# Order of two transfers, and the size of one GELU, in a graph-network layer

**Profiler page.** How to read it: one execution, slowest core, us unless ns; L and a number is a source line. 1 busy time by engine, 2 the same in 40 slices (tenths; PEclk the granted TensorE clock), 3 DMA queues, 4 the chain that set the end, 5 groups by cost and what they waited for, 6 DMA issues and landing times.

```text
span 850.3 us, 25478 instructions
## 1 busy us (share of the span) xinstructions
PE 740.6 (87%) x10916; PEld 567.9 (67%) x10916; DVE 674.8 (79%) x811; ACT 581.4 (68%) x518; POOL 472.8 (56%) x832
## 2 busy tenths in 40 slices
PE   4688998888989989998899989888998888988995
PEld 3566776666767667776677766666776666766774
DVE  5868987669768879787789868878788779767994
ACT  4467776667657767676677767766677677656874
POOL 5665554655446655556655546665456655456612
PEclk8789999899989999999999999999899999999998
DMA  6666556565456674575665555775466565465640
GB/s 188 145 153 145 136 128 140 119 161 118 104 119 161 162 158 114 110 165 122 159 141 142 126 136 125 163 162 128 96 158 147 135 165 129 95 140 137 138 98 13
DMA packets 176304, 114.38 MB, mean 135 GB/s; under 512 B 54848, under 2 KB 165440, under 8 KB 176192
## 3 DMA queue, kind: packets, MB, share of 16 engines
q1 hardware_dynamic: 176192, 112.75, 57.2%
HBM read 81.27 MB, written 31.46 MB: 133 GB/s over the span
## 4 chain that ended last, share of the span: by engine, by line
PE 38%; DMA 22%; DVE 16%; issue 12%; POOL 7%; ACT 3%; SPq 2%; POOLq 0%
DMA xin<-in_xw 21%; PE up L737 15%; PE msg L759 14%; DVE z L616 11%; POOL ab_hl L328 4%; PE p L700 3%; POOL ab_hl L326 2%; ACT ab L460 2%; PE p L701 2%; PE p L776 2%; PE p L775 2%; DVE hpre L589 1%; SPq L231 1%; PE p L768 1%; DVE stats L595 1%
## 5 line engine op out<-in xcount | busy, mean ns | idle before, releaser
L616 DVE TENSOR_TENSOR z<-up,rwa 128x1024 f32<-128x1024 f32 x512 | 603.9, 1218 | 150.2 <-PE up L737 147.8
L493 ACT ACTIVATE g<-z 128x2048 f32<-128x2048 f32 x256 | 491.8, 1921 | 135.7 <-DVE z L616 135.1
L737 PE MATMUL up<-gmov,lsta 114*128 114x512 f32 x1024 | 319.0, 434 | 10.3 <-DMA lsta<-store_s 7.9
L759 PE MATMUL msg<-g,wsel 128*32 128x129 f32 x8192 | 291.3, 285 | 0.1
L759 PEld LDWEIGHTS msg<-g,wsel 128*32 128x32 f32 x8192 | 218.2, 113 | 51.1 <-issue 34.7
L737 PEld LDWEIGHTS up<-gmov,lsta 114*128 114x128 f32 x1024 | 186.2, 202 | 85.1 <-issue 61.6
L400 POOL TENSOR_TENSOR vpe<-mv,eps 128x2 f32<-128x2 f32 x32 | 6.3, 198 | 188.8 <-DVE mv L599 188.8
L700 PE MATMUL p<-xin,w1c 128*128 128x256 f32 x64 | 26.2, 497 | 85.5 <-DMA xin<-in_xw 79.0
L700 PEld LDWEIGHTS p<-xin,w1c 128*128 128x128 f32 x64 | 11.2, 220 | 98.1 <-issue 91.4
L453 ACT ACTIVATE abT<-p,be1c_col 128x256 f32<-128x256 f32 x32 | 15.2, 474 | 73.0 <-PE p L701 72.9
L376 POOL TENSOR_TENSOR wsel<-xin,const 128x512 f32<-128x512 f32 x32 | 35.6, 1114 | 45.0 <-PE msg L759 44.7
(11 more groups left out here) (107 smaller groups left out, 722.2 us busy)
## 6 DMA issues: line engine op xcount, KB each, us to landing
gmov<-store_ab SPq DMA_DIRECT2D x64, 512.0 KB, 5.7
xin<-in_xw SPq DMA_DIRECT2D x32, 576.0 KB, 6.1
store_ab<-ab_hl SPq DMA_DIRECT2D x32, 512.0 KB, 3.7
gmov<-store_ab SPq DMA_DIRECT2D x64, 256.0 KB, 6.6
store_s<-s_hl SPq DMA_DIRECT2D x32, 256.0 KB, 4.0
lsta<-store_s SPq DMA_DIRECT2D x128, 64.0 KB
out_x<-outs SPq DMA_DIRECT2D x32, 128.0 KB, 6.7
store_r<-rT SPq DMA_DIRECT2D x32, 64.0 KB, 1.8
```

Of the source, the lines that this page charges most:

```text
L493: nc.scalar.activation(g[:, s:s + 2, :, 0:D].rearrange("q s t f -> q (s t) f"), z[:, s:s + 2].rearrange("q s t f -> q (s t) f"), ACT.Gelu) ...
L616: nc.vector.tensor_tensor(z[:, u % Z_RING], up[k.unit(u) % U_RING][:], rv.unsqueeze(2).to_broadcast([128, TILES, D]), ALU.mult).then_inc(z ...
L737: last = nc.tensor.matmul(up[n % U_RING][:, 4 * par:4 * par + 4, :].rearrange("q t f -> q (t f)"), selector[:, h], gmov[pair][0:K_ROWS, 2 ...
L759: last = nc.tensor.matmul(msg[32 * c:32 * c + 32, 0:D + 1], ws[:, at0:at0 + 32], g[:, u % Z_RING, tile, 0:D + 1], start=(u % 8 == 0 and tl ...
```

**Starting point.**

| | before |
|---|---|
| median of 3 runs | 849.8 us |
| the profiled execution: time, span | 852.51 us, 850.3 us |
| mean granted TensorE clock | 0.945 |
| busy: PE, PEld | 740.6 us (87%), 567.9 us (67%) |
| busy: DVE, ACT, POOL | 674.8 us (79%), 581.4 us (68%), 472.8 us (56%) |
| DMA queue | 57.2% of the 16 engines' span |
| PE idle, and clock, in 415.6 to 418.2 us | all of 2.6 us, 1.00 |
| PE idle, and clock, in 418.2 to 423.1 us | 0.0 us, 0.65 |
| PE idle, and clock, in 423.1 to 438.0 us | 0.0 us, 1.00 |

**Reference program.**

```python
def _mlp(x, W1, b1, g, beta, W2, b2):
    h = x @ W1 + b1
    mu = jnp.mean(h, axis=-1, keepdims=True)
    var = jnp.var(h, axis=-1, keepdims=True)
    h = (h - mu) * jax.lax.rsqrt(var + LN_EPS) * g + beta
    h = jax.nn.gelu(h, approximate=False)
    return h @ W2 + b2

edge_feat = jnp.concatenate([ei, ej], axis=-1)        # (128, 64, 64, 256)
edge_out = _mlp(edge_feat, We1, be1, ge, bge, We2, be2)
w = adjacency * (1.0 - jnp.eye(n))
messages = jnp.einsum('bij,bijd->bid', w, edge_out)
node_input = jnp.concatenate([slots, messages], axis=-1)
return slots + _mlp(node_input, Wn1, bn1, gn, bgn, Wn2, bn2)
```

**Patch.** SyncE issues the load of x for quad k+3 ahead of the store of the split products of quad k+2. On ScalarE, each batch's GELU is two instructions of 1024 columns, each waiting for its own unit, and the second one signals the batch.

```diff
@@ sync, iteration(k)
                     load_s(k + 1, 0)
+                if (k + 3).exists():
+                    load_x(k + 3)
                 if (k + 2).exists():
                     store_products(k + 2)
-                if (k + 3).exists():
-                    load_x(k + 3)
@@ scalar
             def edge_gelu(k, b):
 
-                act.wait_ge(z_done, k.unit_count(2 * b + 1))
-                s = 2 * b % Z_RING
-                nc.scalar.activation(g[:, s:s + 2, :, 0:D].rearrange("q s t f -> q (s t) f"),
-                                     z[:, s:s + 2].rearrange("q s t f -> q (s t) f"), ACT.Gelu).then_inc(g_done, 1)
+                for u in (2 * b, 2 * b + 1):
+                    act.wait_ge(z_done, k.unit_count(u))
+                    last = nc.scalar.activation(g[:, u % Z_RING, :, 0:D], z[:, u % Z_RING], ACT.Gelu)
+                last.then_inc(g_done, 1)
```

**Effect.** New time over old: 0.8748, so faster.

The changed kernel takes 745.69 us, the median of 4 runs (741.74 to 747.02), against 850.72 us for the kernel before over its 4 runs: a ratio of 0.8748, 95% interval 0.8685 to 0.8811. The forecast was 774 us within 750 to 804, so the direction was right and the gain, 105 us, larger than the range allowed. Ratios and intervals leave out the few executions of a kernel that took over 1.5% longer than its fastest at a lower granted clock, so a ratio can differ a little from that of the medians.

The account below looks back on a forecast made before the run. TensorE, busy for about 90% of the steady stretch, was taken to set the pace. 850 - 79 for x gave 771 us; with up to 25 us off for the clock and 5 to 30 us back for VectorE, 774 us, between 750 and 804.

Parts of the forecast that it names:

- up to 25 us: TensorE's clock, 0.65 just after a wait for x: if such drops go too, up to 25 us more go.
- the part counted as zero: ScalarE's GELU in halves: each batch complete about 0.8 us earlier, counted as no gain.
- The wait for x goes: TensorE before the feature products of L700: x issued 5.3 us earlier per quad, nearly all of 79.0 us goes.
- VectorE has little slack; I give back 5 to 30 us for that: VectorE, with 675 us of work: TensorE will wait more often for scaled units, costing 5 to 30 us.
- The price of the GELU: Halves of an estimated 1.04 to 1.09 us: ScalarE gets 40 to 69 us more, at most 650 us busy.
- The strongest way to the other side: Extra ScalarE time delays its copies: 69 us on the path, x still late, about 865 us; slower given 0.03.

**Why the prediction was wrong by more than its range, though right in direction.**

The main cause of the measured outcome (850.7 to 745.7 us) is the load of x that no longer queues behind a store which waits for GpSimd. With the order of the two transfers changed alone the kernel took 759.8 us, ratio 0.891 (0.8826 to 0.8993), of the full change's 0.8748 (0.8685 to 0.8811). TensorE's wait for x, 79.0 us before, is 0.3 us after the full change. A kernel that kept the old order and loaded x one quad earlier into a fifth slot took 764.7 us (0.8974), so it is x's lateness that cost the time, and not a collision of the two transfers.

**Where the range was left.** The forecast took off 79 us for x and up to 25 us for the clock, counted the GELU in halves as zero and gave 5 to 30 us back for VectorE. The order alone stayed inside its 750 to 804 us. What took the kernel below 750 us is the part counted as zero: with the GELU in halves as well, the profiled execution lost a further 8.9 us of TensorE's idle time (46.4 to 37.5) and 9.4 us of its busy time (714.3 to 704.9).

**The wait for x goes: right.** The forecast took 79.0 us of TensorE's waiting off the path: the queue could be 5.3 us per quad earlier, where 2.5 us were needed (2.7 us for each of the 29 waits). The queue now issues x 3.9 to 5.9 us ahead of the store, and 78.7 us of the wait went. TensorE's idle time fell by 72.2 us in all (109.7 to 37.5), since other waits grew by 6.5 us.

**The GELU in halves, "I count that as zero": this step failed.** Alone it took 831.5 us, ratio 0.9749 (0.9672 to 0.9825). There the copy of the node products, which stands behind a GELU in ScalarE's order, starts 0.40 us earlier and leads through the split and the store to x; TensorE's wait for x fell from 79.0 to 66.7 us, 0.42 us for each of 29 waits. On top of the new order it is worth about 14 us (759.8 to 745.7 us), and there it acts elsewhere. With only one GELU per quad in halves, the one ahead of the copy of `rT` (the transposed reciprocal deviations), 32 of 256, the kernel took 746.9 us: that copy starts 1.04 instead of 1.57 us after TensorE's transpose, the queue comes sooner past its store to the reloads of the first layer's operands, and TensorE's waits at the first unit of a quad fell from 18.5 to 10.9 us. The forecast asked what a batch that completes 0.8 us earlier does for TensorE's weighted sums, which did not wait for it (0.2 us in all after the change), and not what it does for the small copies that stand behind the GELU. The Trainium skill, "Perfetto Trace Analysis", section "Optimizing Scalar/DVE Operations", says that where ScalarE or VectorE is not saturated but causes bubbles on other engines, breaking up instructions may let work complete sooner; the run with the one GELU in halves agrees, with ScalarE busy for 77% of the span and those 7.6 us less of TensorE's waiting.

**The clock: counted as "up to 25 us", it measured 35.7.** No working stood behind the 25 us. With the order alone it was 26.3 us (740.6 to 714.3 us of busy time), so the bound was nearly right for that part, and the rest came with the GELU. In the kernel before, after one wait for x, 0.65 of full speed was granted over 4.9 us. This is a mean of both levels: in the weighted sum there the granted clock was 0.50, 1.2 GHz (length, then busy us of PE, PEld, DVE, ACT, POOL, then granted clock, DMA share, GB/s):

```profile
419.40:421.10 1.70, 1.70 (x32) 1.25 (x28) 0.00 (x0) 0.68 (x2) 0.00 (x0) 0.50 1.03 235
```

After the change the clock is 1.00, 2.4 GHz, from 60 to 700 us. That this comes from the idle stretches themselves was shown by making TensorE wait about 2 us per quad for VectorE in the changed kernel, with the transfers left as they were: 827.7 us, with 56.3 us more idle time and 25.5 us more busy time at a clock of 0.96. The Trainium skill, "Perfetto Trace Analysis", section "Matmul Optimizations", says that the matmul engine scales its power with its utilization, so that matmuls should run back to back. The trace agrees in part: 1.00 where they do, and 0.64 or 0.65 behind some of the gaps, but 1.00 behind others.

**"VectorE has little slack; I give back 5 to 30 us for that": wrong in its mechanism.** After the change VectorE is busy for 597.6 of 640 us in the steady stretch, 93%, and no wait of TensorE's matmuls names its scaled units; VectorE still waits 40.7 us for TensorE. Its 674.7 us of work fit under TensorE's 704.9, and three PSUM buffers let it lag; that the buffers are what makes room is an argument, as no run changed their number. Something did come back, 7.7 us of waits at the first unit of a quad (2.2 to 9.9 us), but with the order alone, where these waits are 18.5 us, the chain of one of them runs over the reload of `gmov` (the split products, read back for the first layer), with VectorE idle. That this lies within the 5 to 30 us is luck.

With the give-back left out and the clock's 25 us in full, the forecast's terms give 850 - 79 - 25 = 746 us, close to the measured 745.7; that would be luck too. The profiled executions have 850.3 - 78.7 - 35.7 + 6.5 = 742.4 us: the clock gave 10.7 us more than the 25, and other waits took 6.5 us back.

**The price of the GELU: over-sized.** 40 to 69 us more of ScalarE's time were forecast from the instructions' lengths. The record of one grew as forecast, 2 x 1060 against 1921 ns, 199 ns for each extra instruction, but the engine's busy time grew only from 581.4 to 602.2 us, 81 ns each (105 ns against the 575.4 us of the order alone), since neighbours overlap: two halves in a row take 2.01 us together. The Trainium skill, "Perfetto Trace Analysis", gives in the section "Optimizing Scalar/DVE Operations" an overhead of about 93 ns for ScalarE on SBUF as engine-busy time, with the profiled latency about twice that; the traces have 81 to 105 and 199 ns. It cost nothing here, as ScalarE was not the bound.

**The strongest way to the other side** was that this extra time delays ScalarE's copies and puts 69 us on the path. The opposite took place: the copies of the node products and of `rT` came earlier.

What stays open: where the rest of the 21 us of the GELU alone comes from. With only the GELU ahead of the copy of the node products in halves the kernel took 839.5 us, 0.9861 (0.9779 to 0.9943), between none and all of it, and x's wait lost 9.9 of the 12.3 us.

**What to carry to other kernels.**

In a queue that issues in program order, put a transfer whose conditions are met ahead of one that still waits for an engine; look at how long the queue sits in each wait, and what stands behind it. Price a gap of the bounding engine together with what its clock does afterwards (here 0.35 to 0.66 us for each us of idle in four kernels with 56 to 72 us of it), and before you give time back to the second engine, look for waits that name it: here it was busy for 93% of the steady stretch, in which none of the first engine's matmuls waited for its results. When an instruction is cut in two, look at what follows it on its own engine, for small copies on the way to a store may gain more than its direct consumer.

**What was not expected of the hardware.**

Idle stretches of the same length on TensorE did not have the same effect: behind one of 2.02 us the granted clock was 0.64 over 4.5 us, behind one of 2.04 us in another quad 1.00. In the kernel before, a wait of 1.20 us was followed by 1.00 over 4.9 us and one of 2.35 us by 0.69 over 4.7 us. What decides between the two stays open. In these two windows of that kernel the clock is the last number but two:

```profile
290.10:295.00 4.90, 4.90 (x76) 3.70 (x77) 2.79 (x3) 3.50 (x6) 4.60 (x8) 1.00 1.05 208
...
341.30:346.00 4.70, 4.70 (x42) 3.28 (x42) 0.52 (x1) 1.89 (x4) 2.49 (x5) 0.69 0.98 198
```

VectorE and GpSimd kept their speed as the span shrank by 13%: one scaling took 1218 ns before and after, and GpSimd's busy time was 472.8 and 471.9 us.
